# Two remainders and two sums moved from VectorE to GpSimd, and the skip term moved from unit 41 to unit 12

## What was changed

The low parts of units 28 and 30 move from VectorE's list to GpSimd's. Their hidden values are then written to SBUF instead of the gate's PSUM bank. The sums `h_re` and `h_im` move to GpSimd as well, at slots 32 and 36; two of the rotations there and the two high parts of the state on ScalarE move one slot ahead. The skip term (`carry`) goes from VectorE's slot 41 to its slot 12.

```diff
-        DVE_LO = [u for u in SPLIT if u >= FOUR_GATES and u % 2 == 0]
+        DVE_LO = [u for u in SPLIT if u >= FOUR_GATES and u % 2 == 0 and u not in (28, 30)]
         POOL_LO = [u for u in SPLIT if u not in DVE_LO]
...
+            def out_sum(name):
+                a, b, op, last = {"h_re": (A, B, ALU.add, "out_im_sin"),
+                                  "h_im": (C, S, ALU.subtract, "out_im_cos")}[name]
+                after(pool, rotate_step, ROTATE, last)
+                after(pool, rotate_sum, ROTATE_SUM, "in_im")
+                pool.tensor_tensor(a, a, b, op).then_inc(rotate_sum, 1)
...
             between = {9: gamma, 15: clamp, 18: re_cos, 20: im_sin, 22: im_cos, 23: re_sin,
-                       29: out_re_cos, 31: out_im_sin, 33: out_re_sin, 35: out_im_cos, 37: state_lo_re,
+                       29: out_re_cos, 30: out_im_sin, 32: h_re, 33: out_re_sin, 34: out_im_cos, 36: h_im, 37: state_lo_re,
                        40: state_lo_im}
...
-                          20: drive_tables, 38: state_hi_re, 41: state_hi_im}
+                          20: drive_tables, 37: state_hi_re, 40: state_hi_im}
...
-                a, b, op, last = {"in_re": (A, B, ALU.subtract, "im_sin"), "in_im": (C, S, ALU.add, "re_sin"),
-                                  "h_re": (A, B, ALU.add, "out_im_sin"),
-                                  "h_im": (C, S, ALU.subtract, "out_im_cos")}[name]
+                a, b, op, last = {"in_re": (A, B, ALU.subtract, "im_sin"), "in_im": (C, S, ALU.add, "re_sin")}[name]
                 after(dve, rotate_step, ROTATE, last)
...
-            recurrence = {15: [(turned, "less_a")], 16: [(turned, "less_b")],
+            recurrence = {12: [(carry,)], 15: [(turned, "less_a")], 16: [(turned, "less_b")],
                           24: [(rotated, "in_re")], 26: [(rotated, "in_im")],
                           27: [(scan, 0, 0), (scan, 0, 1)], 28: [(scan, 1, 0)], 29: [(scan, 1, 1)],
-                          35: [(rotated, "h_re")], 39: [(rotated, "h_im")], 41: [(carry,)]}
+                          }
```

More of the change, by code:

```diff
@@ L568, in out_im_cos, with h_re, h_im @@
                 rotation("out_im_cos", S, IM, cos_t)
+            def out_sum(name):
[4 more added lines that the diff above has]
+                pool.tensor_tensor(a, a, b, op).then_inc(rotate_sum, 1)
+            def h_re():
+                out_sum("h_re")
+            def h_im():
+                out_sum("h_im")
             def state_lo(k):
```

## The computation

```python
x = L0_attn_inputs                      # 16 sequences x 256 tokens x 128
xn = layernorm(x)
# linear recurrence (128 complex channels), along each sequence
h_t = diag_lambda * h_(t-1) + (B_norm @ xn_t)
attn = real(C_complex @ h_t) + xn * D_skip
# mixture of experts: 64 experts, inner width 88, top 8, and a shared one of width 176
routed = sum_e rw[t, e] * ((silu(xn @ Wg[e].T) * (xn @ Wu[e].T)) @ Wd[e].T)
shared = (silu(xn @ Sg.T) * (xn @ Su.T)) @ Sd.T
out = x + attn + routed + shared
```

## Where the time went without the edit

| | before |
|---|---|
| median of 3 runs | 128.33 us (118.14 to 128.45) |
| the profiled execution: its own time | 116.24 us |
| its span on the slowest core | 114.4 us (all cores 113.7 to 114.4) |
| PE busy in the span | 109.1 us (95%) |
| DVE busy | 88.2 us (77%) |
| POOL busy | 76.0 us (66%) |
| ACT busy | 69.8 us (61%) |
| granted TensorE clock | 1.0 on seven cores, 0.998 on one |

### Profiler output for the unedited kernel

The page is one execution under the profiler, slowest core; times in us unless marked ns, Lnnn a source line. Parts: engine busy times, 40 slices in busy tenths (PEclk is TensorE's granted clock), DMA queues, the critical chain, the costliest instruction groups (busy, mean ns, idle before and its releaser), DMA issues.

```text
span 114.4 us, 1499 instructions; the slowest of 8 cores (113.7 to 114.4 us)
## 1 busy us (share of the span) xinstructions
PE 109.1 (95%) x451; PEld 81.1 (71%) x451; DVE 88.2 (77%) x177; ACT 69.8 (61%) x122; POOL 76.0 (66%) x82
## 2 busy tenths in 40 slices
PE   5889999999999999999999999989999999999990
PEld 2267788476666688878887887858878887887760
DVE  0689993999444469595885999999899799997531
ACT  4049999375254899699588676396548844833000
POOL 4337799999753598986789981438847889752000
DMA  2999980003899957896997979937800000000002
GB/s 78 190 305 302 331 285 22 0 0 68 262 230 268 174 103 195 165 198 185 215 205 185 219 125 228 221 72 110 171 0 0 0 0 0 0 0 0 0 0 92
DMA packets 3895, 14.89 MB, mean 130 GB/s; under 512 B 432, under 2 KB 1200, under 8 KB 3888
## 3 DMA queue, kind: packets, MB, share of 16 engines
q0 software_dynamic: 1728, 9.44, 38.2%
q1 hardware_dynamic: 2160, 5.37, 16.6%
HBM read 14.54 MB, written 0.26 MB: 129 GB/s over the span
## 4 chain that ended last, share of the span: by engine, by line
PE 59%; DVE 10%; DMA 10%; POOL 6%; issue 6%; ACT 5%; SPq 0%; DVEq 0%
PE p_y L1035 9%; DMA w_hi<-routed 7%; PE p_g L979 6%; PE p_g L981 5%; PE p_u L981 5%; PE p_u L980 5%; PE p_u L979 5%; PE p_g L980 5%; POOL hid_lo L525 4%; PE p_y L980 3%; PE p_y L979 3%; PE p_y L981 3%; DMA x_in<-x_tok 3%; DVE up_w L785 3%; DVE hid_lo L894 2%
## 5 line engine op out<-in xcount | busy, mean ns | idle before, releaser
L785 DVE TENSOR_TENSOR up_w<-p_u,weight_T 128x512 f32<-128x512 f32 x41 | 28.0, 682 | 10.0 <-PE p_u L981 8.2
L634 ACT ACTIVATE p_g<-p_g 128x512 f32<-128x512 f32 x34 | 19.9, 586 | 23.9 <-PE p_g L981 23.9
L525 POOL TENSOR_TENSOR hid_lo<-hid,hid_hi 128x512 fp32r<-128x512 f32 x19 | 25.4, 1370 | 12.3 <-ACT hid_hi L646 12.3
L979 PE MATMUL p_u<-x_hi,w_hi 128*128 128x512 f32 x43 | 17.1, 398 | 0.0
L981 PE MATMUL p_u<-x_lo,w_hi 128*128 128x512 f32 x43 | 17.1, 398 | 0.0
L979 PE MATMUL p_g<-x_hi,w_hi 128*128 128x512 f32 x36 | 16.6, 460 | 0.5 <-DVE hid_lo L894 0.5
L980 PE MATMUL p_u<-x_hi,w_lo 128*128 128x512 f32 x43 | 17.0, 395 | 0.0
L480 POOL TENSOR_TENSOR w_lo<-raw_w,w_hi 128x512 fp32r<-128x512 f32 x11 | 14.5, 1330 | 1.1 <-ACT w_hi L604 1.1
L981 PE MATMUL p_g<-x_lo,w_hi 128*128 128x512 f32 x36 | 14.3, 397 | 0.0
L800 DVE TENSOR_TENSOR hid<-p_g,up_w 128x512 f32<-128x512 f32 x20 | 13.8, 689 | 0.6
L980 PE MATMUL p_g<-x_hi,w_lo 128*128 128x512 f32 x36 | 14.2, 393 | 0.0
(11 more groups left out here) (179 smaller groups left out, 208.3 us busy)
## 6 DMA issues: line engine op xcount, KB each, us to landing
w_hi<-routed POOLq DMA_DIRECT2D x6, 768.0 KB, 7.1
w_lo<-routed POOLq DMA_DIRECT2D x6, 768.0 KB, 8.2
raw_w<-routed SPq DMA_DIRECT2D x4, 768.0 KB, 8.6
raw_w<-routed SPq DMA_DIRECT2D x3, 256.0 KB, 5.3
x_in<-x_tok SPq DMA_DIRECT2D x2, 128.0 KB, 2.6
raw_lru<-lru_mats SPq DMA_DIRECT2D x1, 256.0 KB, 7.9
x_res<-x_feat SPq DMA_DIRECT2D x1, 256.0 KB, 12.4
y_feat<-early_up SPq DMA_DIRECT2D x2, 128.0 KB, 2.0
```

Of the source, the lines that this page charges most:

```text
L525: pool.tensor_tensor(hid_parts[1][:, u % RING, :], hid[:, u % RING, :], hid_parts[0][:, u % RING, :].bitcast(F32), ALU.subtract).then_inc( ...
L634: act.activation(early_silus[u][0:rows(u), :] if u < EARLY else gate, gate, ACT.Silu).then_inc(silu_ready, 1)
L785: dve.tensor_tensor(up_w[:, u % UP_RING, :], banks[UP_BANK[u]][:, :], weight_T[:, :], ALU.mult).then_inc(up_ready, 1)
L979: pe.matmul(out_, w_hi, m_hi, start=start, stop=False)
```

## Expected

TensorE was taken to bound the kernel where the change acts. Its 0.5 us pause goes, the other moves add nothing: 128.33 less 0.5 is 127.8 us, range 117.3 to 128.9 us.

## Measured

The edit saved 0.62% of the run time.

| | before | after |
|---|---|---|
| median of the runs | 128.12 us (26 runs, from 116.14) | 128.16 us (22 runs, from 115.33) |
| ratio of the undisturbed runs (6 before, 5 after) | | 0.9938, 95% interval 0.9913 to 0.9963 |
| span of core 3 | 114.4 us | 113.5 us |
| DVE busy, 80 to 100 us, core 3 | 18.57 us | 14.69 us |
| POOL busy, 80 to 100 us, core 3 | 15.44 us | 18.36 us |

More than half of the runs of both kernels took about 128 us, the profiled one of after among them, with two or more cores at a granted TensorE clock near 0.83 wherever the cores are on record; that is why the medians agree, and the ratio leaves these runs and a few near 118 us out. The kernel is 0.6% faster: 0.0062 of 116.3 us is 0.7 us. In the profiled execution of after, cores 2 to 7 kept the full clock and span 113.2 to 113.6 us (cores 0 and 1 took 126 us), where all cores of before span 113.7 to 114.4.

What follows compares the result with a forecast made beforehand.

Steps and rivals of the forecast that it cites:

- one pause: TensorE before unit 32's gate product, waiting for VectorE's low part of unit 28: 0.5 us, predicted to go.
- the scans: On VectorE around unit 28's low part: named as why VectorE is behind there; no size given.
- The two sums and the skip term: Work leaving VectorE or its old slot: TensorE did not wait for it, so no gain or cost predicted.
- GpSimd's extra load: GpSimd from 79.73 us to unit 41's low part: four more operations of about 1.3 us fit, costing nothing.
- The way to the other side: GpSimd's sixteen operations stretch to 1.74 us, ending 1.5 us late: 129.4 us, 0.8% slower; no separate chance given.

## Review

### Why the prediction was right, and where it was off

**The cause.** The kernel gained 0.6% (ratio 0.9938, interval 0.9913 to 0.9963) because one PSUM bank came free earlier. Unit 28's gate bank held its hidden values until VectorE had made their low part, at 76.34 us, and TensorE stood before the gate product of unit 32 in the same bank. After the change the values lie in SBUF, and the bank is free when the product is done, near 73.7 us. With only this place changed, and all the work left on VectorE in its order, the undisturbed executions took 0.9933 (0.9908 to 0.9959) of the time before, and the undisturbed cores (those at the full clock and under 115 us) 113.4 us against 114.1: the whole gain. That ratio rests on two executions. With the low parts of units 28 and 30 moved and nothing else it was 0.9955 (0.9928 to 0.9982), also with 113.4 us.

**What bounds the kernel.** The prediction said that TensorE bounds the kernel where the change acts and is busy from the fortieth microsecond to the last products but for one pause. That held: in the changed kernel core 3's TensorE shows no wait after 7 us, and the gain is that pause and no more that can be measured.

**The size of the pause: the step that was off.** The prediction took 0.5 us, the wait column's figure, for what the pause cost. It cost 0.73 us from start to start of the matmuls: two steps took 1.19 us before and 0.46 us after. The wait is counted from the end of a matmul, which in a full stream lies under the next one. The measured gain, 0.0062 of 116.3 us or 0.7 us, agrees with the starts; its interval (0.4 to 1.0 us) does not exclude 0.5.

**Why VectorE was late.** The prediction put it down to the scans, without a row. The trace of the kernel before narrows it: one of the four scans took 1.51 us where another took 0.67, beside a GpSimd operation that ended at 72.83 us.

```profile
71.86 1.51 DVE L919 TENSOR_TENSOR_SCAN lru<-decay,lru 128x256 f32<-128x256 f32 x1
...
74.47 0.67 DVE L919 TENSOR_TENSOR_SCAN lru<-decay,lru 128x256 f32<-128x256 f32 x1
...
71.53 1.30 POOL L525 TENSOR_TENSOR hid_lo<-hid,hid_hi 128x512 fp32r<-128x512 f32 x1 [2.51 <-ACT hid_hi L646]
```

If nothing else had held VectorE, this scan at 0.67 us would have let it finish the low part near 75.5 us, 0.84 us earlier, and TensorE would have taken the bank without a pause at 75.76 us. That is an estimate from these rows; no run moved the scan or the GpSimd operation.

**The two sums and the skip term.** The prediction said that they cost nothing and bring nothing. With only these moved the ratio was 1.0001 (0.9973 to 1.0029). They took 2.9 and 1.6 us of VectorE, but TensorE waited for none of them. The prediction had the skip term near a pause of 2.41 us of VectorE. It fell behind that pause and the operation after it, ahead of a product that came 0.55 us later; TensorE did not wait for that one either.

**GpSimd's extra load.** The prediction let sixteen operations of 1.30 us follow the first rotation back and had the low part of unit 41 end near 103 us as before, against 106.04 us where TensorE wants it. GpSimd's timeline of the changed kernel:

```profile
78.08 1.40 POOL L539 TENSOR_TENSOR lru<-lru,cos_t 128x512 f32<-128x512 f32 x1
79.34 1.39 POOL L525 TENSOR_TENSOR hid_lo<-hid,hid_hi 128x512 fp32r<-128x512 f32 x1
...
83.11 1.36 POOL L575 TENSOR_TENSOR lru<-lru 128x512 f32<-128x512 f32 x1
...
90.79 1.30 POOL L575 TENSOR_TENSOR lru<-lru 128x512 f32<-128x512 f32 x1
...
101.34 1.30 POOL L525 TENSOR_TENSOR hid_lo<-hid,hid_hi 128x512 fp32r<-128x512 f32 x1 [1.65 <-ACT hid_hi L659]
```

It ends at 102.64 us, after a pause of 1.65 us for its high part, and TensorE starts the product that waits for it at 104.86 us: 2.2 us to spare. The load fits. (The 106.04 us of the prediction are from the chain of waits; by TensorE's timeline that matmul started at 105.88 us in the kernel before. The margin hardly changes.)

**The way to the other side.** The prediction priced GpSimd operations stretched to 1.74 us at 0.8% slower. No GpSimd operation from the first rotation back on took more than 1.40 us. What this rival left out is that the stretching would go away with what left VectorE. In the kernel before, three GpSimd operations in this stretch took 1.74 to 1.75 us, beside VectorE's two sums and its skip term, which read two SBUF operands each and took 1.47, 1.47 and 1.62 us. With the low parts alone moved, and the sums and the skip term still on VectorE, three again took 1.75 us; with only the sums and the skip term moved, none took more than 1.38 us.

**The number.** 127.8 us was forecast from a median of 128.33 us, and 128.16 us was measured, against 128.12 us for the kernel before. That the number came out so near is luck: 0.5 us read from a span of 114.4 us was taken off a median of 128.33 us, and that median did not move. The range of 117.3 to 128.9 us would have held with no gain at all. What bears the prediction out is the ratio and the wait that is gone.

### What to carry to other kernels

Ask what a wait is for before asking who is too busy: here VectorE, busy for 9.93 of 10 us around the pause, looked like the cause, and the cure was to let go of a buffer earlier, with the engine's load untouched. Work taken off an engine for which the bottleneck does not wait is worth nothing that could be measured, 4.6 us of it here. Price a gap in a stream of overlapping matmuls from start to start, not by the idle time between the last end and the next start.

### What the runs showed of the hardware

Where a VectorE operation with two SBUF operands met a GpSimd operation here, one was held until the other was nearly done. Timelines of both engines in the kernel before:

```profile
84.86 1.29 POOL L525 TENSOR_TENSOR hid_lo<-hid,hid_hi 128x512 fp32r<-128x512 f32 x1 [1.65 <-ACT hid_hi L646]
...
85.23 1.47 DVE L911 TENSOR_TENSOR lru<-lru 128x512 f32<-128x512 f32 x1
```

The sum starts at 85.23 us, GpSimd's operation ends at 86.15 us and the sum at 86.70 us, 0.55 us later; GpSimd's next began at 86.12 us and took 1.74 us for 1.30 us of work. The Trainium skill, "SBUF — State Buffer", section "SBUF: two separate sides", describes the pair of ports that the two share as an exclusive lock for a whole instruction. These rows agree roughly: the sum took 0.79 us more than the 0.68 us of one alone, where 0.92 us were left of GpSimd's operation, and GpSimd's next took 0.44 us more, where 0.58 us were left of the sum. The scan at 71.86 us, told above, shows the same: it ended 0.54 us after GpSimd's operation.

It can hold VectorE for more than one operation. In the profiled execution with only unit 28's place changed, seven cores spanned 113.3 to 113.7 us and core 5 spanned 116.1 us, at the full clock. Its VectorE and GpSimd:

```profile
63.21 3.13 DVE L912 TENSOR_TENSOR lru<-lru 128x512 f32<-128x512 f32 x1
```

```profile
63.17 1.38 POOL L526 TENSOR_TENSOR hid_lo<-hid,hid_hi 128x512 fp32r<-128x512 f32 x1
64.41 1.38 POOL L540 TENSOR_TENSOR lru<-lru,gnsin_t 128x512 f32<-128x512 f32 x1
```

A sum on VectorE, which began 0.04 us after the first of two GpSimd operations back to back (to 65.79 us), took 3.13 us instead of 0.68, and ended 0.55 us after the second. TensorE then waited 2.1 us in two pauses for low parts. On the other seven cores of the same execution this sum took 0.71 to 1.06 us. In the first example the sum got in between two GpSimd operations, here it did not; what decides that is not shown. The same sum stands at this place in all kernels of this study, and in all of them some executions had a core at 115.4 to 117.2 us with the clock at 0.98 or more. Only this one was traced, so it is not shown that they have the same cause.
